# LayerNorm applied by ScalarE from a root and a shift, and expert counts kept per row tile

## The edit

ScalarE applies both norms as `rstd * x + shift`, with `shift = -mean * rstd`. VectorE makes `vare = var + eps` and `less = -mean`, GpSimd makes `rstd = vare ** -0.5` and `shift = less * rstd`. The second norm is computed twice on ScalarE: once as the 16-bit high half, once in 32 bits. Expert counts are added in two pairwise steps of 16-bit values, and `seen` keeps one count per row tile, which TensorE adds in four matmuls instead of one. The first norm of sequence b+1 moves to ScalarE's place before `k_parts(b, 1)`, and `phi(b, 1)` stands on VectorE before `prep_out` 3 to 5.

```diff
@@ gpsimd
             def root(n, b):
-                pool.wait_ge(ln_aggr[n], TS * b + TS)
-                nc.gpsimd.tensor_tensor(vare[n][:, :], mv[n][:, :, 1], eps[:, :], ALU.add).then_inc(ln_vare[n], 1)
                 pool.wait_ge(ln_vare[n], b + 1)
+                if b >= 1:
+                    pool.wait_ge((xn_ready, xn2_ready)[n], TS * b)
                 nc.gpsimd.tensor_tensor(rstd[n][:, :], vare[n][:, :], mhalf[:, :], ALU.pow).then_inc(ln_rstd[n], 1)
+                pool.wait_ge(ln_less[n], b + 1)
+                pool.wait_ge(ln_rstd[n], b + 1)
+                nc.gpsimd.tensor_tensor(shift[n], less[n], rstd[n][:, :], ALU.mult).then_inc(ln_shift[n], 1)
...
-                        pool.wait_ge(hi_done, 2 * (b - 1) + h + 1)
+                        pool.wait_ge(hi_done, TS * (b - 1) + 2 * h + 2)
+                        pool.wait_ge(xn2_ready, TS * (b - 1) + 2 * h + 2)
@@ scalar
-            def rows_hi(b, h):
-                act.wait_ge(xn2_ready, TS * b + 2 * h + 2)
-                nc.scalar.activation(rows[:, 2 * h:2 * h + 2, 0:H], xn2[:, 2 * h:2 * h + 2], ACT.Copy).then_inc(hi_done, 1)
+            def norm_in(b):
+                act.wait_ge(ln_shift[0], b + 1)
+                if b >= 1:
+                    act.wait_ge(xn_transposed, HC * b)
+                for j in range(TS):
+                    nc.scalar.activation(xn[:, j], x_sb[b % 2][:, j], ACT.Identity, bias=shift[0][:, j:j + 1], scale=rstd[0][:, j:j + 1]).then_inc(xn_ready, 1)
+            def norm_rows(b):
+                act.wait_ge(ln_shift[1], b + 1)
+                if b == 0:
+                    act.wait_ge(zeros_stored, 16 * (NB + 1))
+                else:
+                    act.wait_ge(xrow_stored, 16 * b)
+                act.wait_ge(x1_stored, 16 * (b + 1))
+                for j in range(TS):
+                    nc.scalar.activation(rows[:, j, 0:H], x1_sb[:, j], ACT.Identity, bias=shift[1][:, j:j + 1], scale=rstd[1][:, j:j + 1]).then_inc(hi_done, 1)
+                    nc.scalar.activation(xn2[:, j], x1_sb[:, j], ACT.Identity, bias=shift[1][:, j:j + 1], scale=rstd[1][:, j:j + 1]).then_inc(xn2_ready, 1)
@@ scalar, step
+                if st.after:
+                    norm_in(b + 1)
+                if b + 2 < NB:
+                    act.wait_ge(xn_ready, TS * (b + 1))
+                    act.dma_start(x_sb[b % 2], xv[b + 2]).then_inc(x_loaded[b % 2], 16)
...
-                if b + 2 < NB:
-                    act.wait_ge(xn_ready, TS * (b + 1))
-                    act.dma_start(x_sb[b % 2], xv[b + 2]).then_inc(x_loaded[b % 2], 16)
-                if st.before:
...
-                    rows_hi(b - 1, 0)
+                if st.before:
+                    norm_rows(b - 1)
                 if st.now:
                     prep_out(b, 3)
-                if st.before:
-                    rows_hi(b - 1, 1)
-                if st.now:
                     prep_out(b, 4)
                     prep_out(b, 5)
@@ vector, norm_stats
+                if b >= 1:
+                    dve.wait_ge(ln_shift[n], b)
+                wait_apart(dve, ln_aggr[n], TS * b + TS)
+                nc.vector.tensor_scalar(vare[n][:, :], mv[n][:, :, 1], LN_EPS, None, ALU.add).then_inc(ln_vare[n], 1)
+                nc.vector.tensor_scalar(less[n], mv[n][:, :, 0], -1.0, None, ALU.mult).then_inc(ln_less[n], 1)
@@ vector, step
-                if st.after:
-                    dve.wait_ge(xn_transposed, HC * b + HC)
-                    norm(0, xn, x_sb[(b + 1) % 2], b + 1, xn_ready)
...
-                if st.before:
-                    dve.wait_ge(x1_stored, 16 * b)
-                    norm(1, xn2, x1_sb, b - 1, xn2_ready)
-                if st.now:
+                if st.now:
+                    phi(b, 1)
                     for n in range(3, 6):
                         prep_out(b, n)
-                    phi(b, 1)
                     k_times_v(b, 1)
@@ vector, count_rows
-                    v.tensor_reduce(taken[:, :, :], picks_v.rearrange("p j k e -> p j e k"), AX.X, ALU.add).then_inc(taken_done, 1)
-                    dve.wait_ge(taken_done, b + 1)
-                    link(v.tensor_reduce(taken_sum[:, :], taken[:, :, :].rearrange("p j e -> p e j"), AX.X, ALU.add))
-                v.tensor_tensor(seen[(b + 1) % 2][:, :], seen[b % 2][:, :], taken_sum[:, :], ALU.add).then_inc(seen_done, 1)
+                link(v.tensor_tensor(paired, picks_v[:, :, 0:2], picks_v[:, :, 2:K], ALU.add))
+                v.tensor_tensor(taken[:, :, :], paired[:, :, 0], paired[:, :, 1], ALU.add).then_inc(taken_done, 1)
+                dve.wait_ge(taken_done, b + 1)
+                v.tensor_tensor(seen[(b + 1) % 2][:, :, :], seen[b % 2][:, :, :], taken[:, :, :], ALU.add).then_inc(seen_done, 1)
@@ tensor, rank_rows (and count alike)
-                nc.tensor.matmul(out_all, ones16, seen[b % 2][:, :].unsqueeze(1).to_broadcast([P, TS, E]), start=False, stop=True).then_inc(rank_ready, 1)
+                for j in range(TS):
+                    last = nc.tensor.matmul(out_all, ones16, seen[b % 2][:, j, :].unsqueeze(1).to_broadcast([P, TS, E]), start=False, stop=(j == TS - 1))
+                last.then_inc(rank_ready, 1)
```

More of the change, by code:

```diff
@@ L106, in moe_block @@
         rden = carve(TS * HEADS)
+        less = [carve(TS) for _ in range(2)]
+        shift = [carve(TS) for _ in range(2)]
         carve = carver(arena, ARENA)
@@ L155, in moe_block @@
         carrier = sb("carrier", [P, 1], f32)
-        iota_i = idx8[:, :, :].rearrange("p j k -> p (j k)").bitcast(i32)
+        iota_i = top8[:, :, :].rearrange("p j k -> p (j k)").bitcast(i32)
         iota_e = sb("iota_e", [P, E], f32)
@@ L162, in moe_block @@
         one = sb("one", [P, 1], f32)
-        tiles_i = sb("tiles_i", [P, E], i32)
+        tiles_i = idx8[:, :, :].rearrange("p j k -> p (j k)").bitcast(i32)
         owner = sb("owner", [P, 2], f32)
@@ L168, in moe_block @@
         taken = sb("taken", [P, TS, E], f16)
-        taken_sum = sb("taken_sum", [P, E], f32)
-        seen = [sb(f"seen{n}", [P, E], f16) for n in range(2)]
+        paired = logits[:, :, :].rearrange("p j e -> p (j e)").bitcast(f16).rearrange("p (j k e) -> p j k e", j=TS, k=2)
+        seen = [sb(f"seen{n}", [P, TS, E], f16) for n in range(2)]
         rank = sb("rank", [P, TS * K], f32)
@@ L181, in moe_block @@
         mhalf = sb("mhalf", [P, TS], f32)
-        eps = sb("eps", [P, TS], f32)
         stats = [sb(f"stats{n}", [P, TS, 6], f32) for n in range(2)]
@@ L222, in moe_block @@
         ln_rstd = [sem(f"ln_rstd{n}") for n in range(2)]
+        ln_less = [sem(f"ln_less{n}") for n in range(2)]
+        ln_shift = [sem(f"ln_shift{n}") for n in range(2)]
         xn_ready = sem("xn_ready")
@@ L529, in _ @@
             nc.gpsimd.memset(mhalf[:, :], -0.5).then_inc(consts_made, 1)
-            nc.gpsimd.memset(eps[:, :], LN_EPS).then_inc(consts_made, 1)
             pool.wait_ge(setup_pool, 2)
@@ L536, in _ @@
                                     base=0, pattern=[[-1, HEADS], [0, D]], channel_multiplier=1).then_inc(consts_made, 1)
-            pool.wait_ge(consts_made, 5)
+            pool.wait_ge(consts_made, 4)
             nc.gpsimd.tensor_copy(ident16[:, :], ident32[:, :]).then_inc(consts_made, 1)
@@ L546, in _ @@
             nc.gpsimd.memset(one[:, :], 1.0).then_inc(route_made, 1)
-            nc.gpsimd.memset(seen[0][:, :], 1.0).then_inc(route_made, 1)
+            nc.gpsimd.memset(seen[0][:, :, :], 1 / TS).then_inc(route_made, 1)
             pool.wait_ge(setup_pool, 5)
@@ L774, in step @@
                         prep_out(b, n)
+            norm_in(0)
             xn_out(0)
@@ L804, in _ @@
             dve.wait_ge(setup_dve, 3)
[L806 to L810, removed]
             def phi(b, c):
@@ L936, in count_rows @@
                 dve.wait_ge(picks_made, b + 1)
-                with nc.allow_low_precision(reason="whole numbers up to 4"):
-                    v.tensor_reduce(taken[:, :, :], picks_v.rearrange("p j k e -> p j e k"), AX.X, ALU.add).then_inc(taken_done, 1)
-                    dve.wait_ge(taken_done, b + 1)
-                    link(v.tensor_reduce(taken_sum[:, :], taken[:, :, :].rearrange("p j e -> p e j"), AX.X, ALU.add))
-                v.tensor_tensor(seen[(b + 1) % 2][:, :], seen[b % 2][:, :], taken_sum[:, :], ALU.add).then_inc(seen_done, 1)
+                link(v.tensor_tensor(paired, picks_v[:, :, 0:2], picks_v[:, :, 2:K], ALU.add))
+                v.tensor_tensor(taken[:, :, :], paired[:, :, 0], paired[:, :, 1], ALU.add).then_inc(taken_done, 1)
+                dve.wait_ge(taken_done, b + 1)
+                v.tensor_tensor(seen[(b + 1) % 2][:, :, :], seen[b % 2][:, :, :], taken[:, :, :], ALU.add).then_inc(seen_done, 1)
             picks_v = picks[:, :].rearrange("p (j k e) -> p j k e", j=TS, k=K)
@@ L1074, in _ @@
         def _(pe):
-            pe.wait_ge(consts_made, 6)
+            pe.wait_ge(consts_made, 5)
             pe.wait_ge(consts_loaded, 48)
@@ L1126, in count @@
```

(4 more changed lines are left out.)

## The program it belongs to

```python
# x: [8, 512, 256]; 16 heads of 16; 32 experts, inner width 192, top 4
def layernorm(x):                       # no gain, no bias, eps 1e-5
    return (x - mean(x)) / sqrt(var(x) + eps)

def attn(x):
    q, k, v = split(x @ w_qkv, 3)       # 256 wide each
    q, k = elu(q) + 1, elu(k) + 1
    kv, ks = decay_scan(k * v), decay_scan(k)      # s_t = decay[head] * s_(t-1) + x_t
    den = clip(sum_over_head(q * ks), 1e-6)
    return (q * kv / den) @ w_out

def ffn(x):                             # x: 4096 rows
    top_vals, top_idx = top_k(x @ router_w.T + router_b, 4)
    rw = softmax(top_vals) * 1.8
    routed = sum over the 4 experts e of rw * down_e(silu(gate_e x) * up_e x)
    return routed + shared_down(silu(shared_gate x) * shared_up x)

x = x + attn(layernorm(x))
x = x + ffn(layernorm(x))
```

## The kernel as it stood

| | |
|---|---|
| median of three runs | 715.46 us |
| the profiled execution | 716.33 us, span 714.6 us |
| TensorE matmul busy | 607.5 us, 85% |
| VectorE busy | 511.4 us, 72% |
| ScalarE busy | 417.8 us, 58% |
| GpSimd busy | 472.2 us, 66% |
| mean granted TensorE clock | 0.935 of full speed |

### Profiler output for the unedited kernel

One profiled execution on the slowest core, in us unless ns is written; L12 is line 12 of the kernel. 1 busy time (PEld: TensorE's weight loads), 2 busy tenths in 40 slices (PEclk: granted clock), 3 DMA queues, 4 the chain that ended last, 5 costly groups with the idle time before them and its releaser, 6 DMA issues.

```text
span 714.6 us, 15415 instructions
## 1 busy us (share of the span) xinstructions
PE 607.5 (85%) x4729; PEld 418.5 (59%) x4729; DVE 511.4 (72%) x1934; ACT 417.8 (58%) x1013; POOL 472.2 (66%) x400
## 2 busy tenths in 40 slices
PE   5898897989889694899999999999999999999000
PEld 3565564565556452567777777777777777777000
DVE  3888999889898765777766666666666666666064
ACT  2535525353543423688877777787777887778100
POOL 3233368787875877777077777878777778888300
PEclk9999998999999896999999999999999999999655
DMA  9846485877849484899578878888878888896799
GB/s 289 290 131 184 132 262 169 265 232 212 271 137 291 122 293 137 280 339 345 168 134 140 140 138 138 137 142 147 141 139 138 137 139 141 141 144 96 184 411 382
DMA packets 121459, 140.40 MB, mean 196 GB/s; under 512 B 22626, under 2 KB 110210, under 8 KB 120834
## 3 DMA queue, kind: packets, MB, share of 16 engines
q1 hardware_dynamic: 88816, 97.29, 46.0%
q0 software_dynamic: 29040, 38.68, 29.8%
q10 hardware_dynamic: 3522, 3.44, 1.6%
HBM read 79.19 MB, written 64.89 MB: 202 GB/s over the span
## 4 chain that ended last, share of the span: by engine, by line
PE 58%; DVE 16%; POOL 7%; DMA 5%; issue 5%; ACT 5%; SPq 2%; POOLq 0%; ACTq 0%; DVEq 0%
PE psD L1202 13%; PE psK L1169 12%; PE psQ L1169 12%; PE psT L1141 6%; POOL xlist_scratch L580 3%; DMA acc_scratch<-arena 3%; SPq L511 2%; DMA W<-acc_scratch 2%; PE psK L1218 2%; PE psV L1189 2%; PE psT L1189 2%; DVE stats L786 2%; ACT arena L770 1%; DVE W L836 1%; PE psD L1314 1%
## 5 line engine op out<-in xcount | busy, mean ns | idle before, releaser
L641 POOL DMA_INDIRECT acc_scratch<-arena x159 | 248.8, 1565 | 79.2 <-issue 34.9
L580 POOL DMA_INDIRECT xlist_scratch<-list_row,dest x128 | 136.1, 1063 | 46.4 <-issue 32.9
L1202 PE MATMUL psD<-W,arena 128*128 (+1 forms) x955 | 135.5, 273 | 1.0 <-DVE arena L1006 0.9
L1010 DVE COPY arena<-psT 128x512 f16<-128x512 f16 x191 | 80.9, 424 | 66.3 <-PE psT L1141 65.7
L1169 PE MATMUL psK<-W,arena 128*128 (+1 forms) x576 | 110.3, 328 | 3.4 <-DVE arena L1010 3.4
L1169 PE MATMUL psQ<-W,arena 128*128 (+1 forms) x570 | 109.2, 328 | 1.3 <-DVE arena L1010 1.1
L1202 PEld LDWEIGHTS psD<-W,arena 128*128 128x128 f16 x955 | 85.3, 98 | 7.9 <-DVE arena L1006 1.1
L672 ACT ACTIVATE arena<-arena 128x192 f16<-128x192 f32 x191 | 69.3, 363 | 19.2 <-DVE arena L1034 7.7
L1040 DVE TENSOR_TENSOR arena<-arena 128x64 f16<-128x64 f32 x191 | 43.1, 225 | 50.4 <-ACT arena L672 50.1
L1141 PE MATMUL psT<-ident,arena 128*128 128x128 f16 x764 | 74.7, 221 | 2.6 <-issue 2.4
L1141 PEld LDWEIGHTS psT<-ident,arena 128*128 128x128 f16 x764 | 57.5, 99 | 32.4 <-issue 10.6
(11 more groups left out here) (163 smaller groups left out, 1116.4 us busy)
## 6 DMA issues: line engine op xcount, KB each, us to landing
arena<-xlist_scratch SPq DMA_DIRECT2D x159, 136.0 KB
W<-acc_scratch SPq DMA_DIRECT2D x24, 512.0 KB, 12.8
acc_scratch<-arena SPq DMA_DIRECT2D x16, 512.0 KB, 5.8
arena<-in_L_attn_x_dram SPq DMA_DIRECT2D x10, 512.0 KB, 5.7
arena<-in_L_ffn_down_w_dram SPq DMA_DIRECT2D x23, 192.0 KB
xlist_scratch<-pad_scratch SPq DMA_DIRECT2D x32, 136.0 KB
list_row<-xrow_scratch SPq DMA_DIRECT2D x32, 136.0 KB, 4.8
acc_scratch<-arena SPq DMA_DIRECT2D x33, 128.0 KB, 3.8
```

Of the source, the lines that this page charges most:

```text
L580: nc.gpsimd.indirect_dma_start(xlist[:, :], bass.IndirectOffsetOnAxis(ap=dest[:, n:n + 1], axis=0), list_row[j % LISTS][:, :], None).then_ ...
L641: nc.gpsimd.indirect_dma_start(acc[t % ACCS][:, :], bass.IndirectOffsetOnAxis(ap=token[:, (t - NT) % DEEP:(t - NT) % DEEP + 1], axis=0), y ...
L1010: nc.vector.tensor_copy(xT[t % 2].rearrange("p s c t -> p (s c t)"), psX[t % 2]).then_inc(xT_done, 1)
L1202: last = nc.tensor.matmul(psY[u], aT[u][0:height, part], weights(t - 2, GUW + q * H, H, height), start=(n == 0), stop=(n == len(parts) - 1))
```

## Forecast, written ahead of the run

VectorE looked like the passes' limit, busy over 27 of 30 us, but its total mostly wouldn't count. Seven passes 0.4 us slower, less about 1 us, plus 0.5 us, gave about +2 us; against 3 us: 714.3 us, range 707 to 720.

## On the chip

Slower: a run takes 1.1% more time than it did.

The changed kernel takes 724.08 us, the median of ten runs (721.52 to 729.01), against 717.03 us for ten runs of the kernel before on the same chip. The ratio is 1.0111, 95% interval 1.0083 to 1.0140: it is slower, and outside the range of 707 to 720 us.

The account below looks back on a forecast made before the run.

Parts of the forecast that it names:

- VectorE's relief of about 4 us per pass mostly isn't on the path: In the passes: VectorE is freed of about 4 us each, 30 us over the kernel, but its total mostly doesn't count.
- The store of `x1_sb` must land before its buffer is overwritten, so the second norm can't move far: Before the second norm: a 5.8 us store lands at 178.0 us, hardly before the old norm's start at 178.38 us.
- Eight operations of about 0.41 us take 3.3 us: ScalarE's second norm: eight operations, estimated from 625 ns for 512 elements and 516 ns for 384, take 3.3 us.
- 0.4 us slower in seven passes: ScalarE's chain from second norm through xnT ends at 182.9 us against 182.50 us before, 0.4 us slower in seven passes.
- 3 us credited against it for earlier transposes and a sooner store: First norm's earlier output lets TensorE's transposes run earlier, and a store may land sooner: 3 us together gained.
- The rival: ScalarE's eight operations take 0.45 us or more, delaying every pass by 0.8 us: 721 us; slower by over 0.2%: chance 0.35.
- +0.5 us at the start: At the kernel's start: a loss of 0.5 us, added to the sum.
- About 1 us from the counting in the last pass: Last pass: the changed counting saves about 1 us.

## Afterwards

### Why the prediction was wrong

**The main cause.** The changed kernel is 1.1% slower (724.08 us against 717.03 us), because ScalarE comes later to its copies of the second norm's turned rows, from which the routing and with it the next pass follow. In ScalarE's queue the change puts eight normalising operations, 3.9 us, ahead of weight parts 3 to 5 (of the nine that a pass turns into 16-bit halves) and of these copies, where two wide copies of 0.63 us stood before. In an ordinary pass ScalarE works from the norm to the copies without a gap, and reaches them 0.7 us later than before, though it starts the norm 1.4 us sooner.

A second queue gives the same loss. The change also puts `phi(b, 1)` (two elementwise operations and a scan for the attention, 2.4 us and more) ahead of the same weight parts on VectorE. TensorE's transposes of the second norm's rows go into the PSUM banks of these parts, and get them only when ScalarE and then VectorE have evacuated them. TensorE's idle time in front of these transposes rose from 16.0 to 28.2 us, and the part of it that ended with VectorE's evacuation from 1.7 to 22.3 us. Either queue alone keeps the loss: with `phi` back in its old place alone the ratio stayed at 1.011, with six ScalarE operations in place of eight alone at 1.013. With both mended it was 1.003 (717.30 us), though root and shift still went over GpSimd. The path over GpSimd is thus not the main cause.

What is left of the loss is only in part accounted for. In all profiles with the first norm on ScalarE the reciprocal of the first attention denominators, which marks the first pass, starts 1.6 to 4.4 us later than before (3.4 us in the changed kernel's own), and with the counts alone the kernel took 1.8 us less. With both queues mended the seven periods between the first and the last of these reciprocals add up to 220.2 us, 1.5 us more than before and 4.1 us more than with the counts alone. With the second norm back on VectorE and `phi` in its old place they add up to 215.9 us, as with the counts alone (216.1 us), and the kernel took 717.33 us. These are sums of one profile each.

**"VectorE's relief of about 4 us per pass mostly isn't on the path": right.** VectorE lost 20.8 us of busy time in all and the kernel got slower.

**"The store of `x1_sb` must land before its buffer is overwritten, so the second norm can't move far": the wrong wait.** The prediction took the store's median of 5.8 us and had it land at 178.0 us, just ahead of the old norm at 178.38 us, and so put the new start at 177.4 us, 1.0 us sooner. In that very pass the store was issued at 173.24 us and took 3.4 us, so it was there by 176.7 us. The old norm started when it did since VectorE was busy until then. In the changed kernel ScalarE's wait at the second norm was ended by GpSimd's shift for 9.1 us in all and by the store for 1.7 us. The new start, 1.4 us sooner in the ordinary pass shown, is near the forecast by luck.

**"Eight operations of about 0.41 us take 3.3 us": mis-sized.** They start 0.49 us apart and take 3.9 us; one lasts 589 ns. The estimate was drawn through operations with constant scale and no bias. This is 0.6 us per pass. The Trainium skill, page "ScalarE: Activation LUTs", section "What ACT_TABLE_LOAD costs", states 186 ns + 0.833 ns per element for an activation with immediates, about 93 ns more for each per-partition pointer, and an overlap of about 93 ns. An estimate from that is 585 ns for this one with two pointers, and 492 ns from start to start, and the trace agrees (589 and 490 ns).

**"0.4 us slower in seven passes", with 3 us credited against it for earlier transposes and a sooner store: the step that failed.** The seven periods grew by 6.9 us in place of 2.8, and nothing of the 3 us can be seen. The 0.4 us was read from one ordinary pass. Four of the seven periods grew by 0.2 to 0.6 us, as forecast. The first, third and seventh grew by 1.8, 2.5 and 1.0 us, 5.3 us of the 6.9. There the norm doesn't start sooner by as much, or not at all, while the block of eight operations is as long. In the third pass GpSimd's root starts 18.7 us behind the reciprocal with which the pass begins, in both kernels, as indirect transfers stand ahead of it in GpSimd's queue. The norm starts 0.7 us later than before, with the longer root and the shift in front of it, and the turned rows are reached 1.8 us later. The path over GpSimd costs its part there, which the sum left out. As to the 3 us, TensorE's transposes of the first norm did run about 0.4 us sooner behind the reciprocal. But ScalarE takes their results up only behind its block of eight operations and the weight parts, so this gave nothing back. The order of ScalarE's queue left no room for the credit, and no run shows one.

**The forecast time.** By its own terms, 715.46 + 2.8 - 1 + 0.5 - 3 us, the sum comes to 714.8 us and not 714.3, a small slip beside the 9.8 us between forecast and measured time. The rival, a loss of 0.8 us in every pass and 721 us in all, named the same eight operations and was nearer, but it spread evenly a loss that lies for the most part in three passes.

**VectorE's order in a pass: not weighed at all.** Moving `phi(b, 1)` ahead of weight parts 3 to 5 costs 2.3% by itself in the kernel before (730.99 us). In the changed kernel it is hidden behind ScalarE's block, and shows as soon as this is shortened.

**"+0.5 us at the start": mis-sized.** It was 3.4 us in the profiles of the two kernels, and 1.6 to 4.4 us over all profiles with this norm on ScalarE. VectorE applied the first norm at 8.17 us; ScalarE does it at 10.18 us, as its queue has four setup operations first, which wait for TensorE until 9.63 us. With the norm ahead of them the first transposes started 1.6 us sooner, though the total didn't show it (1.0136, interval 1.0107 to 1.0164).

**"About 1 us from the counting in the last pass": the size of that order, the place another.** With the counts alone the kernel took 713.24 us, ratio 0.9975 (0.9954 to 0.9996), 1.8 us less. In that profile 2.6 us are won between the first and the last reciprocal of the denominators, and nothing in what is left of the kernel.

### What to carry to other kernels

Work moved to an engine with idle time still goes into a queue. Look at what stands behind it there, and which buffers or PSUM banks that later work sets free. The same later work can hang on two queues at once, and then mending one of them shows nothing. Before you believe a run in which one suspect was taken away and nothing was won, read which queue the wait ends at now, and take both away. Don't carry the price of one ordinary pass through all: four of seven periods grew as forecast here, and the three others made 5.3 of 6.9 us. And price an operation by rows of its own form: an activation of this size with scale and bias read from memory cost 0.49 us where the fit through others gave 0.41.

### What the runs showed of the hardware

- VectorE's scan of 128x512 takes 1.22 us alone, and took 2.17 and 3.79 us where it overlapped with GpSimd's subtraction. GpSimd's root of 128x4 took 1.05 us before and 1.97 us beside a scan, and its two subtractions 2.26 us before and 3.15 us beside `phi`'s two elementwise operations and scan. Which of the two is lengthened differs from place to place, so the order of the queues decides also how long the operations are. The Trainium skill, page "SBUF — State Buffer", section "Who interferes with whom", says that a VectorE instruction with two inputs in SBUF contends with a GpSimd instruction that reads SBUF; scan, `phi`'s sums and these GpSimd operations are of that kind, and the traces agree.
- The sum of 128x256 16-bit values took 292 ns and that of 128x128 took 225 to 230 ns, against 1016 ns for a reduction of 128x512 16-bit values to 128x128.
